# One place fewer in both expert blocks of a macaron layer

## The chip, the cores and the metric

One core of a Trainium2 chip runs the kernel. The metric is the device time of one launch in microseconds (us); lower is better.

## The reference

Sixteen sequences of 256 tokens with 256 features go through a macaron layer: half a feed-forward block, attention, half a feed-forward block. Each feed-forward block sends a token to 2 of 16 experts.

```python
x = L0_attn_x                                       # 16 x 256 x 256
x = x + 0.5 * ffn(layernorm(x), gate_w, gate_up_proj, down_proj)
x = x + attn(layernorm(x), w_qkv, w_out)            # 16 heads of 16, causal
x = x + 0.5 * ffn(layernorm(x), gate_w, gate_up_proj, down_proj)

def ffn(x, gate_w, gate_up_proj, down_proj):        # E = 16, I = 128, TOPK = 2
    p = sigmoid(x @ gate_w.T)
    w, idx = top_k(p / p.sum(-1), 2)
    w = w / w.sum(-1)
    gate, up = split(einsum('th,ehf->etf', x, gate_up_proj))
    y = einsum('eti,eih->eth', silu(gate) * up, down_proj)
    return sum of the two chosen y, weighted by w
```

## The kernel before

The 4096 tokens are 32 tiles (NT) of 128. Each is sent to two experts, which makes 8192 rows, sorted by expert into expert tiles of 128 rows of one expert. With 16 experts that need not fill their last tile, the kernel has `NE_T` = 32 x 2 + 16 = 80 places for expert tiles and works through all of them, filled or not, in both blocks. Every engine runs its own program; they meet in semaphores.

First block. The normalised tokens are stored in DRAM as `normed`. VectorE works out `source`, for each place and row the token that belongs there; a row without a token gets the sum zero and so the constant `middle` (2048). For place j GpSimd fetches the rows into one of four places (`fetch`, L1400), TensorE transposes them (L1556), ScalarE copies them (`evac_in`, L1692), TensorE multiplies by gate and up weights (`gate_up_mm`, L1565), which ScalarE has copied from `wgu_sb` (L1706), ScalarE applies silu (L1696), VectorE multiplies (`gated`, L1827), TensorE multiplies by the down weights (`down_mm`, L1572), and VectorE copies the result out with the place's row numbers beside it (`evac_out`, L1832 and L1833). SyncE stores that to `grouped` (L1118). TensorE does in step j the transposes of j + 1, the gate/up product of j and the down product of j - 1. The row numbers stored beside each row are those to which the last block later gives back rows without a token.

Around the end of the first block VectorE's order is written out: place 76, then the blend of the first two token tiles with their gathered results (MIX, L1033), place 77, their moments (MOMENTS, L1763 to L1048), places 78 and 79, the normalisation for attention (NORM, `an`, L1055), and the last `evac_out`. GpSimd gathers results for the first two pairs of token tiles (`attn_gather`, L444) between and behind its fetches. Attention then takes the 16 sequences in a fixed order; its first steps on GpSimd (`attn_pool`), TensorE (Q of sequence 0, L614) and SyncE wait for `ye_ready` to reach 80 or for the stores of all 80 places.

Last block. Rows are scattered into `grouped` as their routing becomes known, in three classes of token tiles (CUT = 0, 16, 28, 32). SyncE loads the places in an order (`ORDER`) in which the class that is known first comes first (L1155); the steps are the same as above (L1240, L1303, L1250, L1297, L1319, L1331, L1262, copy L1338). GpSimd gives each place's 128 results back to token order by an indirect DMA to `returned` (`give_back`, L1206). SyncE then loads for each token tile t its two results (`load_results`, L1171) into one of six places (LATE), VectorE blends them into the token (`combine`, L1345 and L1347), and SyncE stores the tile (L1160) just before it loads tile t + 6. Ahead of the first tile of each class SyncE waits until enough places have been given back: for t = 0 `DONE_0` = 48, for t = 16 `DONE_1` = 72, for t = 28 all. Blends start behind place 57, in three of four steps (`blended_by`), and those left over follow the last place.

Of the kernel before, what the change touches and what calls it, by code (L numbers as in the profile page):

```python
# [7 lines left out]
U32 = mybir.dt.uint32  # L8
I32 = mybir.dt.int32
ALU = mybir.AluOpType  # L10
# [3 lines left out]
P = 128  # L14


def macaron_block(nc, x_in, w_qkv, w_out, gate_w, gate_up, down, out):
# [18 lines left out]
    SURE_1 = (CUT[2] * P * TOPK - E * (P - 1) - E * P) // P // RING * RING  # L36
    ORDER = list(range(SURE_1)) + list(range(SHARED_T, NE_T)) + list(range(SURE_1, SHARED_T))
    DONE_0 = CUT[1] * TOPK + E
    DONE_1 = CUT[2] * TOPK + E
    W = H + 8  # L40
    PLACES_X = 12
    PLACES_Y = 16
# [31 lines left out]
    with ctx:  # L74
# [247 lines left out]
        def stores(n):  # L322

            return 16 * (n // RING)
# [4 lines left out]

        def returns(r, n):  # L330

            return 16 * (len(range(r, n, PLACES_Y)) + (NE_T // RING if r < RING else 0))

        count = [0]

# [25 lines left out]

        def exists(j):

            return not isinstance(j, int) or 0 <= j < NE_T

        block = ctx.enter_context(nc.Block())

# [765 lines left out]
                    store(r, k)  # L1133

        BLEND_FROM, PASSED_AT, EXPERTS_AT = 57, 8, 14
        blended_by = [j for j in range(BLEND_FROM, NE_T) if j % RING]
        AHEAD = PLACES_X - 2

        def last_sync(sp):

            def load(j):

                p = j % PLACES_X
                if j == 0:
                    sp.wait_ge(at["scoreT_done"], 3 * G * B)
                    for r in range(RING):
                        sp.wait_ge(at[f"gathered{r}"], landed_rows(CUT[1] - RING + r))
                elif j == SURE_0:
                    sp.wait_ge(scattered[0], 16 * TOPK * WIDE[1])
                elif j == SURE_1:  # L1150
                    sp.wait_ge(scattered[1], 16 * TOPK * WIDE[2])
                if j >= PLACES_X:
                    sp.wait_ge(l["xe_transposed"], j - PLACES_X + 1)
                    sp.wait_ge(l["idx_ready"], j - PLACES_X + 1)
                sp.dma_start(xl[p], grouped[(NE_T - 1 - ORDER[j]) * P:(NE_T - ORDER[j]) * P, :]).then_inc(xl_loaded[p], 16)  # L1155

            def store(t):

                sp.wait_ge(l["x_done"], t + 1)
                sp.dma_start(out_tiles[:, t, :], x_sb[:, t, :]).then_inc(stored, 16)  # L1160

            def load_results(t):

                a = sum(t >= c for c in CUT[1:-1])
                if t == CUT[a]:
                    for r in range(PLACES_Y):
                        sp.wait_ge(yl_returned[r], returns(r, (DONE_0, DONE_1, NE_T)[a]))
                if t >= LATE:
                    store(t - LATE)
                first_row = ID_0[a] + (t - CUT[a]) * TOPK * P  # L1170
                sp.dma_start(late[:, t % LATE, :, :], returned[first_row:first_row + TOPK * P, :].rearrange("(p k) h -> p k h", k=TOPK)).then_inc(late_loaded[t % LATE], 16)  # L1171

            loaded = 0
            for j in range(NE_T):
                load(j)
                while loaded < NT and j >= BLEND_FROM + AHEAD - 1 and (loaded < LATE or j >= blended_by[loaded - LATE] + AHEAD):
                    load_results(loaded)
                    loaded += 1
            for t in range(loaded, NT):
                load_results(t)  # L1180
            for t in range(NT - LATE, NT):
                store(t)
            sp.wait_ge(stored, 16 * NT)
# [3 lines left out]
        def last_pool(pool):  # L1187

            def scatter_up_to(t):

                for _ in range(scattered_rows[0], TOPK * t):
                    scatter_next(pool)

            scatter_up_to(CUT[1] + BEFORE_ROOT)
            root_l(pool, B - 1)
            pool.wait_ge(at["scoreT_done"], 3 * G * B)
            segments(2)
            segment_starts(pool, 2)
            scatter_up_to(CUT[2])
            before_row = (2, 0, 1, 0)  # L1200

            def give_back(j):

                pool.wait_ge(l["ye_ready"], j + 1)
                into = returned if j < DONE_0 else returned[0:ID_0[0], :] if j < DONE_1 else returned[0:ID_0[1], :]
                nc.gpsimd.indirect_dma_start(into, bass.IndirectOffsetOnAxis(idx[:, j:j + 1], 0), yl[j % PLACES_Y], None)\  # L1206
                    .then_inc(yl_returned[j % PLACES_Y], 16)

            returned_tiles = 0
            for t in range(CUT[2], NT):  # L1210
                for _ in range(before_row[t - CUT[2]]):
                    give_back(returned_tiles)
                    returned_tiles += 1
                scatter_up_to(t + 1)
            for j in range(returned_tiles, NE_T):
                give_back(j)

        def wait_for_expert(eng, j):
# [4 lines left out]
        def last_tensor(pe):  # L1223
# [39 lines left out]

            transpose_in(0)
            read_expert(0)
            for j in range(NE_T + 1):
                if j + 1 < NE_T:
                    transpose_in(j + 1)
                if j < NE_T:
                    gate_up_mm(j)  # L1270
                if j + 1 < NE_T:
                    read_expert(j + 1)
                if j > 0:
                    down_mm(j - 1)
                else:
                    count_class(pe, 2, bank[4])
                    pe.wait_ge(at["left_ready"], 2 * B)
                    passed_class(pe, 1)
                if j == PASSED_AT:
                    passed_class(pe, 2)  # L1280

        def last_scalar(act):

            expert = [act.alloc_register(f"weight{r}_l") for r in range(2)]

            def read_expert(j):

                if j < NE_T:
                    wait_for_expert(act, j)
                    act.reg_load(expert[j % 2], eid[0:1, j:j + 1])  # L1290

            def weights_in(j):

                u = j % 2
                after(act, l["gu_done"], j - 1)
                e = act.snap(expert[u], min_val=0, max_val=E - 1)
                nc.scalar.copy(wgu_l[u][:, :, :], wgu_sb[:, e, :, :]).then_inc(l["weights_ready"], 1)  # L1297

            def evac_in(j):

                u = j % 2
                act.wait_ge(l["xe_transposed"], j + 1)
                nc.scalar.copy(xeT[:, u, :, :].rearrange("p c n -> p (c n)"), bank[u][:, 0:H]).then_inc(l["xeT_ready"], 1)  # L1303

            for j in range(2):
                read_expert(j)
                weights_in(j)
            read_expert(2)
            odds(act, B - 1)
            nc.scalar.preload_act_table(ACT.Silu)  # L1310
            evac_in(0)
            for j in range(NE_T):
                u = j % 2
                if j > 0 and rows_made[0] < NT:
                    make_row(act)
                if j + 1 < NE_T:
                    evac_in(j + 1)
                act.wait_ge(l["gu_done"], j + 1)
                nc.scalar.activation(silu[:, u, :], bank[2 + u][:, 0:I], ACT.Silu).then_inc(l["silu_ready"], 1)  # L1319
                if j + 2 < NE_T:  # L1320
                    weights_in(j + 2)
                    read_expert(j + 3)

        def last_vector(dve, weights_left):

            def expert_tile(j):

                u = j % 2
                if j < NE_T:
                    dve.wait_ge(l["silu_ready"], j + 1)  # L1330
                    nc.vector.tensor_tensor(hid[:, u, :], bank[2 + u][:, I:2 * I], silu[:, u, :], ALU.mult).then_inc(l["hid_ready"], 1)  # L1331
                    nc.vector.tensor_copy(idx[:, j:j + 1], xl[j % PLACES_X][:, H:H + 1].bitcast(U32)).then_inc(l["idx_ready"], 1)
# [25 lines left out]
                pass  # L1358
            assert tiles < PASSED_AT and tiles + 2 < SURE_0
            combined = 0  # L1360
            for j in range(tiles, NE_T + 1):
                expert_tile(j)
                if j == EXPERTS_AT:
                    experts_of(dve, 2)
# [17 lines left out]
        def first_pool(pool):  # L1382
# [28 lines left out]
                fetch(j)  # L1411
            pool.wait_ge(s["source_ready"], 3)
            begin, apart = DONE + 2 * RING - 1, 6
            for j in range(SURE, NE_T):
                fetch(j)
                if j == begin:
                    stored_up_to(DONE)
# [61 lines left out]
        def first_tensor(pe):  # L1479
# [67 lines left out]

            body = RING
            alone = SURE - 1
            loops = (NE_T - alone - 1) // body  # L1550

            def transpose_in(r, loaded):
                u = r % 2
# [68 lines left out]
            pe.wait_ge(s["eid_ready"], 2)  # L1622
            with pe.Fori(0, loops) as m:
                steps(m, range(alone, alone + body))
            steps(loops, range(alone, NE_T + 1 - loops * body))

        @block.tensor
        def _(pe):
# [14 lines left out]
        def first_scalar(act):  # L1643
# [104 lines left out]
            with act.Fori(rounds, NK - 1) as k:  # L1748
                for r in range(RING):
                    expert_step(k, r)  # L1750
            for r in range(RING):
                expert_step(NK - 1, r)

        @block.scalar
# [30 lines left out]
        def first_vector(dve):  # L1785
# [43 lines left out]
            def evac_out(r, j, k):  # L1829
                dve.wait_ge(s["down_done"], j + 1)  # L1830
                later(dve, ye_stored[r], k, 16, 0)
                nc.vector.tensor_scalar(ye[r][:, H:W].bitcast(U32), ye[r][:, H:W].bitcast(U32), float(RING * P), None, ALU.add)  # L1832
                nc.vector.tensor_copy(ye[r][:, 0:H], bank[6 + r % 2][:, 0:H]).then_inc(s["ye_ready"], 1)  # L1833

            def beside(point):
                j = BESIDE[point]
# [168 lines left out]
            attn_part(dve, MOMENTS, 0, 0)  # L2005
            expert_round(NK - 1, range(2, RING))
            attn_part(dve, NORM, 0, 0)
            expert_round(NK - 1, range(RING, RING + 1))

        @block.vector  # L2010
        def _(dve):
# [38 lines left out]
```

## Time and profile before

| what | us |
|---|---|
| median of 3 runs | 720.78 |
| lowest and highest run | 717.83, 722.32 |
| the profiled execution | 717.37 |
| its span, first to last instruction | 715.6 |
| TensorE busy | 622.0 |
| VectorE busy | 524.0 |
| ScalarE busy | 441.0 |
| GpSimd busy | 409.2 |

The profile is of one execution; starts are us from the first instruction. PE is TensorE's matmul, PEld its weight load, DVE VectorE, ACT ScalarE, POOL GpSimd, SPq the DMA issues of SyncE. L1565 is a line of the kernel. The chain of waits goes back from the last instruction, at each step to what released it.

### The profile page before, as it was taken

How to read it: one execution, taken by the hardware profiler on the slowest of the kernel's cores; microseconds unless marked ns; L12 is line 12 of the kernel's file. 1: busy time of each engine (PE TensorE's matmuls, PEld its weight loads, DVE VectorE, ACT ScalarE, POOL GpSimd, SP SyncE). 2: the span in 40 equal slices, each digit the busy share in tenths (PEclk: the TensorE clock that was granted, in tenths of full speed). 3: DMA queues.
4: the chain of work that ended last, by engine and by line, in shares of the span. 5: the costliest groups of instructions: out<-in, count | busy, mean ns of one | idle time of the engine just before them, and what ended most of it. 6: DMA issues, size and time to landing. Idle time of an engine off the chain costs nothing.

```text
span 715.6 us, 17097 instructions
## 1 busy us (share of the span) xinstructions
PE 622.0 (87%) x5232; PEld 500.0 (70%) x5233; DVE 524.0 (73%) x1657; ACT 441.0 (62%) x1087; POOL 409.2 (57%) x542
## 2 busy tenths in 40 slices
PE   2738999999867999999999989989987699999980
PEld 2527889999745777677777756766664489999970
DVE  6888664444559888788888899898798564444886
ACT  1625467767524767666666665666877686676750
POOL 6205356667554556555555565427776877777770
PEclk9957999999999999999999999999999899999995
DMA  8794355566865444334543433424462546666989
GB/s 265 230 357 132 102 165 173 169 185 177 160 172 159 128 133 119 108 99 129 137 120 109 132 87 104 121 78 133 139 222 74 195 147 215 204 187 202 375 306 316
DMA packets 96919, 121.02 MB, mean 169 GB/s; under 512 B 12352, under 2 KB 83280, under 8 KB 96848
## 3 DMA queue, kind: packets, MB, share of 16 engines
q1 hardware_dynamic: 82992, 81.82, 37.2%
q0 software_dynamic: 13824, 38.29, 19.0%
q8 instruction: 38, 0.62, 0.4%
q14 instruction: 33, 0.27, 0.1%
q10 hardware_dynamic: 32, 0.02, 0.0%
HBM read 51.99 MB, written 38.34 MB: 126 GB/s over the span
## 4 chain that ended last, share of the span: by engine, by line
PE 62%; DVE 18%; POOL 5%; ACT 5%; DMA 4%; issue 4%; DVEq 0%; SPq 0%; ACTq 0%; POOLq 0%
PE bank L1250 10%; PE bank L1565 8%; PE bank L614 7%; PE bank L1262 4%; PE bank L690 4%; PE bank L1572 4%; PE bank L623 4%; PE bank L710 4%; DVE mx L1070 4%; PE bank L669 2%; PE bank L1240 2%; PE bank L1556 2%; ACT pr L819 2%; POOL pr L536 2%; DMA spare<-normed,source 2%
## 5 line engine op out<-in xcount | busy, mean ns | idle before, releaser
L1070 DVE TENSOR_REDUCE mx<-bank 128x2 f32<-128x512 f32 (+1 forms) x192 | 125.9, 683 | 10.7 <-PE bank L646 7.3
L1400 POOL DMA_INDIRECT spare<-normed,source x80 | 76.6, 957 | 78.2 <-PE bank L1556 47.1
L819 ACT ACTIVATE pr<-bank 128x512 f32<-128x512 f32 x192 | 101.4, 610 | 26.1 <-PE bank L669 13.8
L536 POOL TENSOR_SCALAR_AFFINE_SELECT pr<-pr 128x512 f32<-128x512 f32 x112 | 69.9, 647 | 43.2 <-ACT pr L819 42.6
L1206 POOL DMA_INDIRECT returned<-shared,source x80 | 78.0, 976 | 24.4 <-issue 18.0
L1250 PE MATMUL bank<-xeT,shared 128*128 128x128 f32 x640 | 86.7, 279 | 5.2 <-ACT xeT L1303 5.2
L1565 PE MATMUL bank<-xeT,shared 128*128 128x128 f32 x640 | 87.0, 280 | 0.1
L1250 PEld LDWEIGHTS bank<-xeT,shared 128*128 128x128 f32 x640 | 79.8, 196 | 5.5 <-issue 5.4
L1565 PEld LDWEIGHTS bank<-xeT,shared 128*128 128x128 f32 x640 | 80.0, 196 | 0.5 <-issue 0.5
L444 POOL DMA_INDIRECT gathered_rows<-grouped,slot x64 | 68.9, 1076 | 14.9 <-issue 12.1
L1827 DVE TENSOR_TENSOR act_rows<-bank,act_rows 128x128 f32<-128x128 f32 x80 | 23.3, 292 | 59.2 <-ACT act_rows L1696 58.8
L614 PE MATMUL bank<-anT,wqk 128*128 128x256 f32 x256 | 60.6, 381 | 1.8 <-ACT anT L780 1.8
L690 PE MATMUL bank<-pr,v_sb 128*32 128x256 f32 (+1 forms) x1024 | 54.9, 332 | 6.7 <-POOL pr L536 4.8
L1331 DVE TENSOR_TENSOR act_rows<-bank,act_rows 128x128 f32<-128x128 f32 x80 | 23.2, 290 | 50.0 <-ACT act_rows L1319 50.0
L451 POOL TENSOR_TENSOR rstd<-var,minus_half 128x2 f32<-128x2 f32 x16 | 12.0, 750 | 83.1 <-DVE var L1048 83.1
L614 PEld LDWEIGHTS bank<-anT,wqk 128*128 128x128 f32 x256 | 46.3, 190 | 7.7 <-ACT anT L780 2.6
L690 PEld LDWEIGHTS bank<-pr,v_sb 128*32 128x32 f32 x1024 | 26.9, 109 | 34.0 <-issue 13.1
L1262 PE MATMUL bank<-wd_sb,act_rows 128*128 x160 | 48.7, 387 | 1.4 <-DVE act_rows L1331 1.4
L1572 PE MATMUL bank<-wd_sb,act_rows 128*128 x160 | 49.1, 389 | 0.4 <-DVE act_rows L1827 0.2
L1297 ACT COPY shared<-wgu_sb 128x512 f32 x80 | 48.8, 612 | 0.1
L1706 ACT COPY shared<-wgu_sb 128x512 f32 x80 | 48.7, 610 | 0.0
L1696 ACT ACTIVATE act_rows<-bank 128x128 f32<-128x128 f32 x80 | 22.2, 277 | 40.6 <-PE bank L1565 40.6
(349 smaller groups left out, 1506.3 us busy)
## 6 DMA issues: line engine op xcount, KB each, us to landing
shared<-parts SPq DMA_DIRECT2D x154, 128.0 KB
grouped<-pr SPq DMA_DIRECT2D x80, 132.0 KB
spare<-grouped SPq DMA_DIRECT2D x80, 132.0 KB, 2.7
spare<-parts SPq DMA_DIRECT2D x70, 128.0 KB
shared<-returned SPq DMA_DIRECT2D x32, 256.0 KB, 5.5
normed<-shared SPq DMA_DIRECT2D x8, 512.0 KB, 3.3
wgu_sb<-_L_ffn_gate_up_proj_dram SPq DMA_DIRECT2D x8, 512.0 KB, 8.8
wd_sb<-in_L_ffn_down_proj_dram SPq DMA_DIRECT2D x8, 512.0 KB
```

The lines of the kernel that those rows point to most:

```text
L444: nc.gpsimd.indirect_dma_start(got[r][j], None, results, bass.IndirectOffsetOnAxis(slot[:, t, j:j + 1], 0))\
L536: nc.gpsimd.affine_select(out=m, in_=m, compare_op=ALU.is_ge, fill=0.0, base=0, pattern=[[0, 4], [1, P]], channel_multiplier=-1).then_inc( ...
L614: last = nc.tensor.matmul(dst[:, e * S:(e + 1) * S], wqk[:, c, x, e, :], anT[:, c, :], start=(c == 0), stop=(c == HC - 1))
L690: last = nc.tensor.matmul(bankC[j * VW:(j + 1) * VW, cols + kt * P:cols + S], v_sb[b % 2][:, kt, 4 * n + j, :], rhs, start=(kt == 0), stop ...
L819: nc.scalar.activation(dst.rearrange("p h n -> p (h n)"), bank[n % 3][:, :], ACT.Exp).then_inc(at["exp_ready"], 1)
L1070: nc.vector.tensor_reduce(mx[:, u, h0:h0 + nh], bank[3 + n % 2][:, :].rearrange("p (h k) -> p h k", h=nh), AX.X, ALU.max).then_inc(at["max ...
L1206: nc.gpsimd.indirect_dma_start(into, bass.IndirectOffsetOnAxis(idx[:, j:j + 1], 0), yl[j % PLACES_Y], None)\
L1250: last = nc.tensor.matmul(bank[2 + u][:, h * P:(h + 1) * P], wgu_l[u][:, c, h * I:(h + 1) * I], xeT[:, u, c, :], start=(c == 0), stop=(c = ...
L1262: nc.tensor.matmul(bank[6 + u][:, 0:H], hid[:, u, :], wd_sb[:, e, :], start=True, stop=True).then_inc(l["down_done"], 1)
L1400: nc.gpsimd.indirect_dma_start(xe[r], None, normed, bass.IndirectOffsetOnAxis(source[:, j:j + 1], 0)).then_inc(xe_loaded[r], 16)
L1565: last = nc.tensor.matmul(bank[2 + u][:, h * P:(h + 1) * P], wgu_tile[u][:, c, h * I:(h + 1) * I], xeT[:, u, c, :], start=(c == 0), stop=( ...
L1572: nc.tensor.matmul(bank[6 + u][:, 0:H], hid[:, u, :], wd_sb[:, e, :], start=True, stop=True).then_inc(s["down_done"], 1)
```

## The change

A new constant `USED` = 79 takes the place of `NE_T` = 80 wherever places are worked through: in all loops of both blocks, in the waits on returned places, and in the list after which blends may stand. `DONE_1` falls by one, to 71. Sizes of buffers, DRAM tensors and tables still go by 80. In the first block SyncE still stores 80 places: for place 79 VectorE only advances the row numbers (`number_out`), and the rest of what is stored is left from place 75.

```diff
+    USED = NE_T - 1
-    DONE_1 = CUT[2] * TOPK + E
+    DONE_1 = CUT[2] * TOPK + E - 1
...
         def returns(r, n):
-            return 16 * (len(range(r, n, PLACES_Y)) + (NE_T // RING if r < RING else 0))
+            return 16 * (len(range(r, n, PLACES_Y)) + len(range(r, USED, RING)) * (r < RING))
...
         def exists(j):
-            return not isinstance(j, int) or 0 <= j < NE_T
+            return not isinstance(j, int) or 0 <= j < USED
...
-        blended_by = [j for j in range(BLEND_FROM, NE_T) if j % RING]
+        blended_by = [j for j in range(BLEND_FROM, USED) if j % RING]
...
-                        sp.wait_ge(yl_returned[r], returns(r, (DONE_0, DONE_1, NE_T)[a]))
+                        sp.wait_ge(yl_returned[r], returns(r, (DONE_0, DONE_1, USED)[a]))
...
-            for j in range(NE_T):
+            for j in range(USED):
                 load(j)
...
-            for j in range(returned_tiles, NE_T):
+            for j in range(returned_tiles, USED):
                 give_back(j)
...
-            for j in range(SURE, NE_T):
+            for j in range(SURE, USED):
                 fetch(j)
...
-            loops = (NE_T - alone - 1) // body
+            loops = (USED - alone - 1) // body
...
-            steps(loops, range(alone, NE_T + 1 - loops * body))
+            steps(loops, range(alone, USED + 1 - loops * body))
...
-            for r in range(RING):
+            for r in range(USED - (NK - 1) * RING):
                 expert_step(NK - 1, r)
...
+            def number_out(r, j):
+                dve.wait_ge(ye_stored[r], stores(j))
+                nc.vector.tensor_scalar(ye[r][:, H:W].bitcast(U32), ye[r][:, H:W].bitcast(U32), float(RING * P), None, ALU.add)\
+                    .then_inc(s["ye_ready"], 1)
...
             expert_round(NK - 1, range(2, RING))
             attn_part(dve, NORM, 0, 0)
-            expert_round(NK - 1, range(RING, RING + 1))
+            number_out(USED % RING, USED)
```

The same replacement stands in the loops of TensorE, ScalarE and VectorE of the last block.

## Rows read from the trace of the kernel before

**Rows 1.** The chain that ended last, its share of the span by engine.
```profile
PE 62%; DVE 18%; POOL 5%; ACT 5%; DMA 4%; issue 4%; DVEq 0%; SPq 0%; ACTq 0%; POOLq 0%
```
**Rows 2.** Windows: stretch, us, busy by engine, granted clock, DMA share, GB/s.
```profile
180.00:185.00 5.00, 3.63 (x29) 3.13 (x28) 1.98 (x9) 2.66 (x8) 2.39 (x3) 1.00 1.00 148
```
**Rows 3.** The chain in order of time around the first block's end: start, us.
```profile
172.44 0.89 PE bank L1565 x8
...
173.99 0.89 PE bank L1565 x8
...
178.31 6.06 DMA spare<-normed,source
...
185.12 7.12 DMA spare<-normed,source
```
**Rows 4.** The fetches of the first block, line L1400, all 80.
```profile
DMA to landing us min/median/max: 2.7/3.2/7.1
```
**Rows 5.** Instructions in order of time, 172 to 205: start, us, engine, line.
```profile
186.81 0.94 POOL L1400 DMA_INDIRECT spare<-normed,source  x1 [0.74 <-PE bank L1556]
...
190.32 0.44 PE L1556 MATMUL bank<-ident,spare 128*128 128x128 f32 x2 [0.71 <-DMA spare<-normed,source]
...
192.00 0.29 DVE L1827 TENSOR_TENSOR act_rows<-bank,act_rows 128x128 f32<-128x128 f32 x1 [1.78 <-ACT act_rows L1696]
...
192.29 0.44 PE L1556 MATMUL bank<-ident,spare 128*128 128x128 f32 x2 [0.20 <-DMA spare<-normed,source]
...
192.61 0.87 DVE L1033 SCALAR_TENSOR_TENSOR mix<-gathered_rows,weight,x_sb 128x256 f32<-128x256 f32 x2
...
195.94 0.28 DVE L1827 TENSOR_TENSOR act_rows<-bank,act_rows 128x128 f32<-128x128 f32 x1
...
196.37 0.69 PE L1572 MATMUL bank<-wd_sb,act_rows 128*128 x2
...
197.18 0.42 DVE L1833 COPY pr<-bank 128x256 f32<-128x256 f32 x1
...
197.26 0.69 PE L1572 MATMUL bank<-wd_sb,act_rows 128*128 x2 [0.20 <-DVE act_rows L1827]
197.51 0.73 DVE L1055 TENSOR_SCALAR an<-x_sb,moment,rstd 128x256 f32<-128x256 f32 x2
...
198.23 0.42 DVE L1833 COPY pr<-bank 128x256 f32<-128x256 f32 x1
```
**Rows 6.** Start of attention: one window, and three rows in order of time.
```profile
209.00:210.00 1.00, 1.00 (x3) 0.28 (x1) 0.14 (x2) 0.00 (x0) 0.73 (x1) 0.50 0.55 153
...
199.69 3.72 PE L614 MATMUL bank<-anT,wqk 128*128 128x256 f32 x16 [0.68 <-ACT anT L780]
...
206.64 3.42 PE L623 MATMUL bank<-wv,anT 128*128 128x272 f32 x8 [3.23 <-DVE left L1060]
...
223.34 2.00 PE L623 MATMUL bank<-wv,anT 128*128 128x272 f32 x8
```
**Rows 7.** SyncE from 640: one wait (total, times, longest), one store.
```profile
SPq L1167 <- DMA returned<-shared,source: 9.5, 2, 7.7
...
689.89 0.34 SPq L1160 DMA_DIRECT2D out_dram<-x_sb  x1
```
**Rows 8.** GpSimd's returns of places 70, 71 and 79.
```profile
685.79 0.96 POOL L1206 DMA_INDIRECT returned<-shared,source  x1 [0.30 <-issue]
687.05 0.96 POOL L1206 DMA_INDIRECT returned<-shared,source  x1 [0.30 <-issue]
...
697.37 1.03 POOL L1206 DMA_INDIRECT returned<-shared,source  x1 [0.30 <-issue]
```
**Rows 9.** VectorE's copy of place 71.
```profile
684.12 0.41 DVE L1338 COPY shared<-bank 128x256 f32<-128x256 f32 x1
```
**Rows 10.** Windows before the last wait ends.
```profile
675.00:680.00 5.00, 5.00 (x41) 4.70 (x41) 4.08 (x15) 3.50 (x11) 3.78 (x5) 1.00 1.08 403
...
685.00:690.00 5.00, 5.00 (x40) 4.60 (x39) 4.49 (x15) 3.44 (x11) 3.78 (x5) 1.00 0.52 197
```

More of the change, by code:

```diff
@@ L1265, in last_tensor @@
             read_expert(0)
-            for j in range(NE_T + 1):
-                if j + 1 < NE_T:
+            for j in range(USED + 1):
+                if j + 1 < USED:
                     transpose_in(j + 1)
-                if j < NE_T:
+                if j < USED:
                     gate_up_mm(j)
-                if j + 1 < NE_T:
+                if j + 1 < USED:
                     read_expert(j + 1)
@@ L1286, in read_expert @@
             def read_expert(j):
-                if j < NE_T:
+                if j < USED:
                     wait_for_expert(act, j)
@@ L1311, in last_scalar @@
             evac_in(0)
-            for j in range(NE_T):
+            for j in range(USED):
                 u = j % 2
@@ L1315, in last_scalar @@
                     make_row(act)
-                if j + 1 < NE_T:
+                if j + 1 < USED:
                     evac_in(j + 1)
@@ L1319, in last_scalar @@
                 nc.scalar.activation(silu[:, u, :], bank[2 + u][:, 0:I], ACT.Silu).then_inc(l["silu_ready"], 1)
-                if j + 2 < NE_T:
+                if j + 2 < USED:
                     weights_in(j + 2)
@@ L1328, in expert_tile @@
                 u = j % 2
-                if j < NE_T:
+                if j < USED:
                     dve.wait_ge(l["silu_ready"], j + 1)
@@ L1360, in last_vector @@
             combined = 0
-            for j in range(tiles, NE_T + 1):
+            for j in range(tiles, USED + 1):
                 expert_tile(j)
```

## The prediction

> **What bounds the kernel now.** I read the chain of waits first. TensorE holds most of it [rows 1], so a tile that disappears looks like a tile's worth of TensorE time. How much that is, the chain shows inside either expert block: the gate/up matmuls of one tile start at 172.44 and those of the next at 173.99, 1.55 us apart, with the down product and the transposes between them and no gap [rows 3]. Two blocks lose one tile each, so 2 x 1.55 = 3.1 us is the gain that the change would have if both blocks were TensorE-bound to their last tile. The rest of the reading is whether they are, because a tile taken from the end of a block is worth what its end waits for, not what its middle costs.
>
> **The end of the first block isn't TensorE-bound.** The chain leaves TensorE at 178.31 and stands on two fetches, 6.06 and 7.12 us long [rows 3], where a fetch in this kernel usually lands 3.2 us after its issue [rows 4]. In 180 to 185 us the 16 DMA engines are busy all the time (share 1.00) and move only 148 GB/s [rows 2], so their packets are slow, not many. The code offers a reason: an unfilled slot of `source` holds zero plus `middle`, so a tile that no token reaches reads row 2048 of `normed` 128 times. Counting the routing of the inputs as drawn, 24 + 16 + 31 = 71 of the 80 tiles hold tokens and tiles 71 to 79 hold none; the slow fetches are of these. That one hot row makes them slow is my inference. What the trace gives is the order: tile 77's transposes start at 190.32 when its fetch lands, tile 78's at 192.29 [rows 5], 1.97 us apart instead of 1.55.
>
> Who carries the end from there? On VectorE, `gated` of tile 76 starts at 192.00 as soon as tile 77's late fetch lets TensorE go on. Behind it `expert_round` has the blend of attention tile pair 0 (192.61), its moments, and only then `gated` of tile 78 (195.94, ends 196.22). TensorE's down product of tile 78 starts 0.15 us later at 196.37, `evac_out` of 78 copies at 197.18, and the normalisation `an` that begins the attention starts at 197.51 [rows 5]. The blend and the moments fill VectorE between those two `gated`.
>
> **The end of the last block is a queue of transfers.** After tile 79 the chain is loads of returned rows, blends and stores. SyncE waits 7.7 us for returned rows in one piece, then stores tile 10 at 689.89 and goes on with the load of result tile 16 [rows 7]. That wait stands in `load_results`: the first tile of class 1 (t = 16) waits until tiles 0 to `DONE_1` - 1 = 71 have been given back. From then to the end of the span 715.6 - 689.89 = 25.7 us pass, in which loads, blends and stores follow each other through six places (`LATE`). Before the wait ends the DMA engines have room (0.52 busy in 685 to 690, against 1.08 in 675 to 680) [rows 10], so an earlier end of this wait starts the queue earlier.
>
> And what ends the wait? The return of tile 71 is issued by GpSimd at 687.05 [rows 8], though VectorE had copied that tile at 684.12 to 684.53 [rows 9]. GpSimd is 2.5 us behind and issues returns 1.26 us apart (685.79, 687.05), not 1.55 [rows 8].
>
> **The change, part by part.**
>
> First block, removed: one fetch on GpSimd (186.81, 0.94 us), two transposes, four gate/up matmuls, one down product, the three ScalarE steps and two VectorE copies of tile 79. `gated` of tile 76, 77 and 78, the blend, the moments and the down product of 78 stay where they are. The one item ahead of `an` that goes is `gated` of 79, and VectorE would wait there anyway, for the down product of 78 that runs from 196.37 to 197.06. The gate/up matmuls of 79 also stand ahead of that down product on TensorE, but without them it would still wait for `hid` of 78, ready at 196.22. So `an` moves by 0, at most by the 0.15 us between. Fetch 79 was issued when 77 and 78 were in flight and starts behind them on its queue; if it took some of their room, freeing that could bring 77 and 78 in earlier. Bounds: 0, and 1.55 us if the block were TensorE-bound after all. I take 0.1, since the rows of the chain on both sides of `an` belong to work that stays.
>
> First block, added: `number_out`, one copy-sized instruction of 8 columns, after `an`; it takes the place of the evacuation at 198.23 [rows 5] and is shorter, so `ye_ready` reaches 80 some 0.3 us earlier. GpSimd's attention start, the store of tile 79's row numbers on SyncE and the first Q matmul wait for that count; the Q matmuls start at 199.69 [rows 6], behind the normalisation, not behind the count, so this is worth 0. The cover is about 1 us; without it the step would cost its 0.2 us. The four gathers of attention pair 1, queued on GpSimd behind fetch 79, issue about 1.2 us earlier; nothing up to `an` waits for them. The loop of TensorE runs 15 rounds and five steps written out, not 16 and two: the same matmuls.
>
> Attention: nothing is touched; it shifts as a whole with `an`.
>
> Last block, removed: load, transposes, matmuls, copy and return of tile 79. Tiles 0 to 78 keep their order and times. `DONE_1` falls to 71, so load 16 waits for the return of tile 70, which GpSimd issued 687.05 - 685.79 = 1.26 us before that of 71. The same eight returns are still to come at that moment (71 to 78 instead of 72 to 79), the same 16 loads and 22 stores, so I let the whole tail move by 1.26 us. The last tiles' own wait (t = 28, all returns) is no bound: the last return is issued at 697.37 [rows 8], and load 28 only comes some 7 us later. One blend moves from between two tiles to behind the last one; VectorE gets tile 79's product and copy off its hands in the same place, and in this stage waits for transfers, so I put it at 0, and at 0.5 us if VectorE should turn out to be what is late. Bounds for this block: 1.55 us if returns were paced by TensorE, and 0.3 if the transfers of the tail were already as dense as they can be.
>
> A rule of the skill would price the first block otherwise. The Trainium skill, "DMA: Bandwidth & Descriptors", section "Anatomy of one DMA — SWDGE (gpsimd) path", gives a GpSimd DMA a fixed 2.0 us plus its bytes at 436 GB/s; for 128 KB an estimate of 2.3 us. By that no fetch would be late with four in flight, the block would be TensorE-bound, and its tile would be worth the full pitch, as in the first rival. The 7.12 us of the trace speak against it here.
>
> **Sum.** 0.1 + 1.26 = about 1.3 us. The profiled execution took 717.37 us with a span of 715.6 (1.8 us lie around it), and would take 716.1. It is the fastest of the runs shown; against the median of 720.78 the forecast is 720.78 - 1.3 = 719.5 us. The three runs before lie 4.5 us apart and 1% is 7.2 us, about what a measurement of this kernel can tell from no change; the predicted gain is 0.2%.
>
> **Rivals.**
>
> *Both tiles count in full.* The late fetches are an accident of this execution, or dropping one frees the others. Then 1.55 + 1.55 = 3.1 us, and up to 0.7 us more for the 260 KB of the last tile's load and return at the 403 GB/s of 675 to 680 [rows 10]: 717.7 to 717.0. For it: the whole middle of both blocks. Against it: rows 3 and 5 at the first end and the 1.26 us pace of rows 8 at the second.
>
> *The tail gives it back.* The queue from 690 on is full, so starting it earlier only lengthens its transfers: 0 to 0.5 us gained, 720.8 to 720.3. For it: a DMA share above 1 in 675 to 680 [rows 10]. Against it: the share of 0.52 just before the wait ends.
>
> *Slower: TensorE's clock falls one step earlier.* At the change of stage TensorE has almost no slack of work: the granted clock is at its lower level (0.50, that is 1.2 GHz) in 209 to 210, after an idle stretch, and the eight V matmuls at 206.64 take 3.42 us where the same eight take 2.00 at 223.34 [rows 6]. Without tile 79 TensorE stops at 197.06 instead of 197.95 [rows 5], ahead of the Q and K matmuls (16 in 3.72 us). If the clock falls before these, they take 3.72 x 3.42 / 2.00 = 6.4 us, 2.6 more, all on the chain: 1.3 lost in sum, 722.1. It decides from the point at which the fall comes before about 202 us. The Trainium skill, "TensorE: Matmul & The Clock Gate", section "What's actually happening", says that the low level is the default and activity releases it, which is the direction of this rival. The Q and K matmuls of the trace ran at the high level and only the V matmuls behind the longer pause at the low one, so it gets a small chance.
>
> *It doesn't do what it says.* A place that still counts 80 tiles would leave the time at 720.8. I find none: all steps, waits and returns go by `USED`.
>
> **How the numbers follow.** Forecast 0.52, both in full 0.2, given back 0.13, slower by the clock 0.12, no effect 0.03. The forecast's 719.5 with half of the 4.5 us of spread on either side is 717.3 to 721.7; the range takes in the fuller gain (717.0) with most of that spread below it, and the slower case (722.1) above: 715.2 to 722.5. No case reaches 7.2 us by itself, so the chances of faster or slower by over 1% are only what a disturbed median leaves: 0.02 each, and 0.96 within 1%.
>
> **What would show it.** In the profile after: the late fetches are still there, and `an` starts within 0.3 us of 197.5; SyncE's long wait before load 16 ends 1.2 to 1.4 us earlier than 689.9 (less any shift of the first block), and from there to the end of the span it is still 25 to 26 us; GpSimd still returns every 1.26 us. I am wrong if `an` starts 1 us or more earlier, if the stretch after the wait becomes longer, or if the granted clock is 0.50 in the Q matmuls.

## The result and the profile after

The changed kernel is slower: median 722.74 us (22 runs, 717.70 to 725.68) against 720.06 us (22 runs, 714.79 to 724.41), ratio 1.0049 with a 95% interval of 1.0027 to 1.0071. The forecast was 1.3 us faster. The time moved the other way, by more than its interval, and is above the upper end of the stated range (722.5). A ratio leaves out runs more than 1.5% above the fastest of their kernel; medians and means take all runs.

In the end of the first block the same work stays in the way as forecast. The first fence is the changed kernel in order of time, the rows that answer to [rows 5] and [rows 6]: start, us, engine, line (one line further down than before).

```profile
192.61 0.87 DVE L1039 SCALAR_TENSOR_TENSOR x_sb<-gathered_rows,weight,mix 128x256 f32<-128x256 f32 x2
...
195.24 0.28 DVE L1828 TENSOR_TENSOR act_rows<-bank,act_rows 128x128 f32<-128x128 f32 x1
...
195.67 0.69 PE L1573 MATMUL bank<-wd_sb,act_rows 128*128 x2 [0.76 <-DVE act_rows L1828]
...
196.81 0.73 DVE L1056 TENSOR_SCALAR an<-x_sb,moment,rstd 128x256 f32<-128x256 f32 x2
...
197.69 1.09 PE L591 MATMUL bank<-ident,an 128*128 128x128 f32 x4 [1.33 <-DVE an L1056]
...
199.45 6.09 PE L615 MATMUL bank<-anT,wqk 128*128 128x256 f32 x16 [0.67 <-ACT anT L781]
...
208.19 3.53 PE L624 MATMUL bank<-wv,anT 128*128 128x272 f32 x8 [2.65 <-DVE left L1061]
211.52 0.73 DVE L1056 TENSOR_SCALAR an<-x_sb,moment,rstd 128x256 f32<-128x256 f32 x2 [0.86 <-POOL rstd L452]
```

The down product of 78 still waits for `hid` of 78, and `an` comes at 196.81 instead of 197.51, more than the 0.3 us that the prediction allowed; how much of that is the change, the averages further down show. Then the 16 Q and K matmuls take 6.09 us instead of 3.72 [rows 6]. Ahead of them TensorE pauses 0.76, 1.33 and 0.67 us; at the same three places of the kernel before it was 0.20 [rows 5], 0.43 (row at 198.39 below) and 0.68 us. From `an` of the first pair to `an` of the second pass 14.71 us; in the kernel before it was 12.46 (197.51 to the row at 209.97 below). The second fence is the kernel before, these two rows and a window of it; the third has windows of the changed kernel (granted clock, DMA share and GB/s are the last three columns).

```profile
198.39 0.63 PE L590 MATMUL bank<-ident,an 128*128 128x128 f32 x4 [0.43 <-DVE an L1055]
...
209.97 0.73 DVE L1055 TENSOR_SCALAR an<-x_sb,moment,rstd 128x256 f32<-128x256 f32 x2 [0.86 <-POOL rstd L451]
...
202.00:204.00 2.00, 1.41 (x7) 0.90 (x5) 0.98 (x2) 1.24 (x3) 1.39 (x3) 1.00 0.41 107
```

```profile
198.00:200.00 2.00, 1.33 (x5) 0.87 (x4) 0.00 (x0) 0.58 (x1) 1.57 (x6) 0.50 0.35 124
...
202.00:204.00 2.00, 2.00 (x6) 1.55 (x6) 0.12 (x1) 0.58 (x1) 1.25 (x2) 0.50 0.34 104
204.00:206.00 2.00, 1.54 (x7) 0.98 (x5) 1.32 (x3) 1.04 (x2) 0.00 (x0) 0.93 0.53 139
...
420.00:430.00 10.00, 7.17 (x73) 4.03 (x71) 9.64 (x21) 4.65 (x13) 7.10 (x10) 0.81 0.19 52
430.00:440.00 10.00, 10.00 (x79) 7.01 (x78) 7.67 (x20) 5.33 (x15) 2.17 (x3) 0.85 0.43 123
```

TensorE's granted clock stands at 0.50, its lower level of 1.2 GHz, through nearly all of Q and K, and rises only at their end (0.93 in 204 to 206). It was 1.00 there before. In this execution it falls again in the second half of attention, as the two lowest rows show; the profiled execution before has 1.00 in both of these windows.

The last block goes as forecast: the last wait is shorter, and what follows it is not longer. The next fence is SyncE's long wait, its store and GpSimd's returns of places 70, 71 and 78 in the changed kernel, which answer to [rows 7] and [rows 8].

```profile
SPq L1168 <- DMA returned<-shared,source: 8.1, 3, 6.3
...
697.18 0.34 SPq L1161 DMA_DIRECT2D out_dram<-x_sb  x1
...
694.41 0.96 POOL L1207 DMA_INDIRECT returned<-shared,source  x1 [0.30 <-issue]
695.68 0.96 POOL L1207 DMA_INDIRECT returned<-shared,source  x1 [0.30 <-issue]
...
704.62 0.96 POOL L1207 DMA_INDIRECT returned<-shared,source  x1 [0.30 <-issue]
```

The longest wait is 6.3 us instead of 7.7 [rows 7]. The store leaves 2.77 us after the return of place 70 was issued; before, it left 2.84 us after that of place 71 [rows 7, 8]. From the store to the end of the span it is 722.4 - 697.18 = 25.2 us, against 25.7. The late fetches are there as before, in the chain of the changed kernel too; its second row here is the first half of Q and K:

```profile
182.53 6.96 DMA spare<-normed,source
...
199.45 3.79 PE bank L615 x8
```

### The profile page after: what moved, and what is told of

Read it like the earlier page. It is cut to its first block, busy times and chain, and to the rows that moved or that the text cites. A ratio compares the mean times of both kernels' runs of the same rounds, so it can differ in the third digit from the quotient of the medians.

```text
span 722.4 us, 17008 instructions
## 1 busy us (share of the span) xinstructions
PE 631.1 (87%) x5208; PEld 504.7 (70%) x5209; DVE 524.8 (73%) x1652; ACT 440.0 (61%) x1081; POOL 407.3 (56%) x540
## 4 chain that ended last, share of the span: by engine, by line
PE 58%; DVE 13%; POOL 9%; ACT 5%; issue 5%; DMA 5%; SPq 4%; DVEq 0%; POOLq 0%; ACTq 0%
PE bank L1566 8%; PE bank L615 7%; PE bank L1251 6%; PE bank L691 5%; POOL grouped L481 4%; PE bank L1573 4%; PE bank L711 4%; PE bank L624 4%; PE bank L670 3%; PE bank L1263 3%; DVE mx L1071 3%; ACT pr L820 3%; PE bank L644 2%; PE bank L1557 2%; POOL pr L537 2%
## 5 line engine op out<-in xcount | busy, mean ns | idle before, releaser
L1251 PE MATMUL bank<-xeT,shared 128*128 128x128 f32 x632 | 85.3, 279 | 5.3 <-ACT xeT L1304 5.3
L1566 PE MATMUL bank<-xeT,shared 128*128 128x128 f32 x632 | 86.0, 280 | 0.1
L1251 PEld LDWEIGHTS bank<-xeT,shared 128*128 128x128 f32 x632 | 78.5, 195 | 5.7 <-issue 5.5
L1566 PEld LDWEIGHTS bank<-xeT,shared 128*128 128x128 f32 x632 | 79.1, 197 | 0.6 <-issue 0.5
L615 PE MATMUL bank<-anT,wqk 128*128 128x256 f32 x256 | 63.0, 392 | 1.8 <-ACT anT L781 1.8
L691 PE MATMUL bank<-pr,v_sb 128*32 128x256 f32 (+1 forms) x1024 | 56.8, 341 | 6.4 <-POOL pr L537 4.5
L615 PEld LDWEIGHTS bank<-anT,wqk 128*128 128x128 f32 x256 | 48.0, 197 | 8.6 <-ACT anT L781 2.7
L1573 PE MATMUL bank<-wd_sb,act_rows 128*128 x158 | 48.3, 388 | 1.0 <-DVE act_rows L1828 0.8
L1263 PE MATMUL bank<-wd_sb,act_rows 128*128 x158 | 47.8, 384 | 1.4 <-DVE act_rows L1332 1.4
L808 ACT COPY oT<-bank 128x256 f32<-128x256 f32 x64 | 24.0, 375 | 38.3 <-PE bank L691 38.1
```

Of the source, the lines that this page charges most:

```text
L615: last = nc.tensor.matmul(dst[:, e * S:(e + 1) * S], wqk[:, c, x, e, :], anT[:, c, :], start=(c == 0), stop=(c == HC - 1))
L691: last = nc.tensor.matmul(bankC[j * VW:(j + 1) * VW, cols + kt * P:cols + S], v_sb[b % 2][:, kt, 4 * n + j, :], rhs, start=(kt == 0), stop ...
L1251: last = nc.tensor.matmul(bank[2 + u][:, h * P:(h + 1) * P], wgu_l[u][:, c, h * I:(h + 1) * I], xeT[:, u, c, :], start=(c == 0), stop=(c = ...
L1263: nc.tensor.matmul(bank[6 + u][:, 0:H], hid[:, u, :], wd_sb[:, e, :], start=True, stop=True).then_inc(l["down_done"], 1)
L1566: last = nc.tensor.matmul(bank[2 + u][:, h * P:(h + 1) * P], wgu_tile[u][:, c, h * I:(h + 1) * I], xeT[:, u, c, :], start=(c == 0), stop=( ...
L1573: nc.tensor.matmul(bank[6 + u][:, 0:H], hid[:, u, :], wd_sb[:, e, :], start=True, stop=True).then_inc(s["down_done"], 1)
```

## The experiments

Sequence 0 is the first that attention takes, sequence 1 the second. Theory A: the work that place 79 gave TensorE was off the path but kept its clock up; without it the clock falls ahead of Q and K of sequence 0, which are on the path. Rival B: the loss is in the last block (the moved blend, the earlier queue). Rival C: the clock's later falls come by their phase, any shift of the work moves them, and the end of the first block isn't the place. Rival D: another part of place 79 in the first block costs it (gathers issued earlier, steps written out, VectorE's order). Each timed kernel has 12 runs.

**1. Only the last block leaves place 79 out.**

```diff
-    USED = NE_T - 1
+    USED = NE_T - 0
+    USED_L = NE_T - 1
...
```

`USED_L` replaces `USED` throughout the last block.

> Only the last block leaves place 79 out; the first block works through 80 as before. Theory A (the clock falls at the end of the first block because TensorE stops earlier there): this part is innocent, 1.3 to 1.8 us faster than before, ratio about 0.998, and the Q and K matmuls of sequence 0 take 3.7 us at the high clock. Rival B (the loss is in the last block: the moved blend, the earlier load queue): slower, ratio about 1.005, with the tail after SyncE's long wait over 27 us.

Ratio 0.9965 (0.9933 to 0.9997), median 717.5 us, a little more gain than A expected, and Q and K of sequence 0 take 3.72 us in its profile. Rival B is out: this half is a gain.

**2. Only the first block leaves it out** (`USED` = 79, `USED_L` = 80).

> Only the first block leaves place 79 out. Theory A: all of the loss is here and the gain of the last block is missing, so slower than the full change: ratio 1.006 to 1.008 to before, with the Q and K matmuls of sequence 0 at the low clock (6.1 us). Rival B: ratio 0.999 to 1.000.

Ratio 1.0057 (1.0022 to 1.0092), median 723.83 us, Q and K 5.41 us:

```profile
200.03 5.41 PE L616 MATMUL bank<-anT,wqk 128*128 128x256 f32 x16 [0.68 <-ACT anT L782]
```

All of the loss is in this half. It is a little below the range that A gave, with the range inside the interval. From `an` to `an` it is 13.50 us here, so the 14.71 us of the changed kernel aren't needed for the loss.

**3. The full change with 12 filling matmuls around the change of stage.**

```diff
+        def keep_busy(n):
+            for _ in range(n):
+                nc.tensor.matmul(bank[4][:, 0:P], ident[:, :], ident[:, :], start=True, stop=True)
...
+                    if isinstance(j, int) and j == USED:
+                        keep_busy(3)
                     if exists(j - 1):
                         down_mm((r - 1) % 2, j - 1, expert_of(r - 1))
...
                 if kind == NORM:
+                    if b == 0:
+                        keep_busy(6)
                     after(pe, at["an_ready"], 2 * b + 2)
...
                     last.then_inc(at["an_transposed"], 1)
+                    if b == 0:
+                        keep_busy(3)
```

> The full change, and 12 matmuls of the identity into an unused bank on TensorE at the end of the first block (3 before the down product of 78, 6 before the transposes of the attention's first tile pair, 3 behind them), some 2.7 us of work without any other effect. Theory A: the clock stays high until Q and K are through (3.7 us for the 16), the loss goes and the gains of the blocks show: ratio 0.996 to 0.999. Rival B, or a cost of the written-out steps on TensorE: no better than the full change, 1.004 to 1.007. Rival C (the clock's falls elsewhere in the attention, at 224, 420 to 440, 470, 520 to 580 us of the changed kernel, carry the loss and come with any shift of the work): Q and K faster but the total still 1.002 to 1.005.

Ratio 0.9993 (0.9952 to 1.0034). Q and K are back at the high clock:

```profile
195.44 1.50 PE L583 MATMUL bank<-ident 128*128 128x128 f32 x12
196.84 0.66 PE L598 MATMUL bank<-ident,an 128*128 128x128 f32 x4
197.33 0.83 PE L583 MATMUL bank<-ident 128*128 128x128 f32 x6
198.17 3.72 PE L624 MATMUL bank<-anT,wqk 128*128 128x256 f32 x16
```

The ratio lies just outside A's range, and the interval holds A's range, a part of C's, and no change: for the place it speaks through its profile, not through its time.

**4. The kernel before with 5 such matmuls** (2 ahead of the transposes, 3 behind).

> The kernel before with 5 such matmuls at the same place (2 before the transposes, 3 behind them). Theory A: the kernel before mostly has the high clock there already, so little changes: ratio 0.996 to 1.000. Rival C: the time moves with the shift of the clock's falls, either way by up to 3 us.

Ratio 1.0007 (0.9973 to 1.0041): nothing that can be told from no change, and just outside A's range. Where Q and K of sequence 0 already had the high clock, no gain from filling shows.

**5. The first block without place 79, but with its TensorE work.** 2, 4 and 2 matmuls on the identity stand where place 79 had its transposes, gate/up and down products; on top of experiment 2:

```diff
+                    elif j == USED - 1:
+                        keep_busy(2)
                     if exists(j):
                         gate_up_mm(r, j)
+                    else:
+                        keep_busy(4)
...
+                    if isinstance(j, int) and j == USED:
+                        pe.wait_ge(s["ye_ready"], USED - 1)
+                        keep_busy(2)
```

> Only the first block leaves place 79 out, but TensorE does the matmuls that place 79 had, on the identity into an unused bank and at the same places of its program: 2 ahead of the gate/up product of 78, 4 ahead of the down product of 78, 2 behind it. Fetch, ScalarE's and VectorE's steps of place 79 stay out. Theory A (the missing TensorE work lets the clock fall ahead of Q and K): the loss of the first block's part goes, ratio 0.998 to 1.002 to before, against 1.0057 without these matmuls, with Q and K of sequence 0 in about 3.7 us. Rival D (the loss comes from another part of place 79, the earlier gathers, the steps written out, or VectorE's order): still 1.004 to 1.007.

Ratio 0.9994 (0.9958 to 1.0031), against 1.0057 without these matmuls, and Q and K at the high clock:

```profile
195.15 0.61 PE L1484 MATMUL bank<-ident 128*128 128x128 f32 x4
196.64 0.63 PE L592 MATMUL bank<-ident,an 128*128 128x128 f32 x4 [0.88 <-DVE an L1057]
197.94 3.72 PE L616 MATMUL bank<-anT,wqk 128*128 128x256 f32 x16 [0.68 <-ACT anT L782]
```

Fetch, gathers, ScalarE, VectorE and the written-out steps are as in experiment 2. D's range was 1.004 to 1.007 and lies above the interval; the intervals of 2 and 5 just overlap (1.0022 and 1.0031).

**6. The filling of 3, and 22 matmuls more behind Q and K** (13 ahead of V of sequence 0, 6 and 3 around the transposes of sequence 1).

> The full change with the 12 matmuls of the first filling, and 13 more ahead of the V product of sequence 0 (into its pause of 3.2 us), 6 ahead of the transposes of sequence 1 and 3 behind them. Theory A: the clock stays high through V of sequence 0, which takes 2.0 instead of 3.5 us, so 1.0 to 2.0 us faster than the first filling: ratio 0.995 to 0.998. Rival C (later falls come by their phase and take it back): 0.998 to 1.002.

Ratio 0.9966 (0.9922 to 1.0011), in A's range, with the interval reaching into C's; the means of all runs, 718.99 and 720.60 us, give 0.998. V took 2.1 us instead of 3.5, but `an` to `an` 12.39 us, as with a slow V in experiment 3 (12.40). So the slow V of [rows 6] doesn't hold up the next `an`, and A's reason, that V would give the gain, is not shown. The intervals of 3 and 6 overlap.

**7. Experiment 1 with filling** (2 and 3 at the change of stage, then as in 6).

> 80 places in the first block, 79 in the last, with 5 filling matmuls at the change of stage, 13 ahead of V of sequence 0 and 9 around the transposes of sequence 1. Theory A: the gain of the last block (0.9965 without filling) and 1 to 2 us for V: ratio 0.993 to 0.997. Rival C: 0.995 to 0.999, no better than without filling.

Ratio 0.9967 (0.9931 to 1.0002): in A's range and in C's, and no better than 0.9965 without filling, as C had it.

**8. The kernel before, TensorE's products of place 79 in the first block cut to 8 columns.** Of the four gate/up matmuls two are left, of 8 columns; the transposes stay. Place 79 holds no token.

```diff
-                for h in range(2):
+                thin = isinstance(j, int) and j == NE_T - 1
+                for h in range(1 if thin else 2):
...
+                        if thin:
+                            last = nc.tensor.matmul(bank[2 + u][:, 0:8], wgu_tile[u][:, c, 0:I], xeT[:, u, c, 0:8],
+                                                    start=(c == 0), stop=(c == HC - 1))
+                            continue
...
+                w = 8 if isinstance(j, int) and j == NE_T - 1 else H
...
```

> The kernel before with all 80 places in both blocks, but TensorE's products of place 79 in the first block cut to 8 columns (place 79 holds no token, so the result is not touched); its fetch, transposes, ScalarE's and VectorE's steps, waits and counts stay. Theory A: this alone brings the low clock to Q and K more often: ratio 1.001 to 1.006, mean granted clock 0.003 to 0.01 lower than before. Rival D: 0.998 to 1.000.

Ratio 1.0019 (0.9983 to 1.0055), in A's range, with D's inside the interval, and Q and K at 3.72 us in its profile. The time is inconclusive. The profile is against A's wording: cutting the columns while transposes, waits and a late small down product stay does not bring the fall here. Q and K of sequence 1 take 5.40 us in it, but such a fall comes in the kernel before too (9 to 12).

**9 to 12. Both kernels profiled twice more.**

> The changed kernel once more, for a second profile. Theory A: the clock falls between the end of the first block and the V matmuls of sequence 0, early enough to slow Q and K (16 matmuls over 4.5 us instead of 3.7) in most executions of this kernel. Rival C: Q and K are as often fast as slow here, and the loss is spread over later falls.

> As the run before: Theory A has Q and K of sequence 0 over 4.5 us in at least one of the two; Rival C makes two fast ones as likely as not.

> The kernel before once more, for a second profile. Theory A: Q and K of sequence 0 take 3.7 us at the high clock, and the normalisation that begins the attention starts 16.0 to 16.3 us after the transposes of place 73, against 15.0 to 15.5 in the changed kernel.

> As the run before: theory A has Q and K of sequence 0 at the high clock, 3.7 us for the 16 matmuls, and rival C a slow pair in one of the two.

Q and K of sequence 0, the changed kernel twice, then the kernel before twice:

```profile
198.83 5.99 PE L615 MATMUL bank<-anT,wqk 128*128 128x256 f32 x16 [0.68 <-ACT anT L781]
```

```profile
199.32 5.77 PE L615 MATMUL bank<-anT,wqk 128*128 128x256 f32 x16 [0.68 <-ACT anT L781]
```

```profile
196.73 3.72 PE L614 MATMUL bank<-anT,wqk 128*128 128x256 f32 x16 [0.68 <-ACT anT L780]
```

```profile
198.28 3.72 PE L614 MATMUL bank<-anT,wqk 128*128 128x256 f32 x16 [0.68 <-ACT anT L780]
```

A holds for the clock at sequence 0. What was expected of `an` missed: it came 14.8 and 15.4 us after the transposes of place 73 in the two profiles of the kernel before, not 16.0 to 16.3, and 15.1 and 15.6 us in those of the changed kernel. The end of the block differs from one execution to the next: from the transposes of 73 to those of 79 the first profile of the kernel before has 12.55 us, these two 11.21 and 11.61.

The same two profiles show what the first one doesn't. In the kernel before Q and K of sequence 1 can be the slow ones (6.43 us instead of 3.72), and then they are on the chain. The rows are of its second profile: the chain, the transposes of sequence 2, and `an` of sequence 0.

```profile
209.60 6.43 PE bank L614 x16
...
226.47 0.60 PE L590 MATMUL bank<-ident,an 128*128 128x128 f32 x4
...
194.55 0.73 DVE L1055 TENSOR_SCALAR an<-x_sb,moment,rstd 128x256 f32<-128x256 f32 x2
```

From `an` of sequence 0 to the transposes of sequence 2 the three profiles of the kernel before take 27.89, 31.92 and 31.93 us, those of the changed kernel 31.81, 32.01 and 31.45. So the slow Q and K of sequence 0 are not a loss that an execution of the kernel before always escapes: two of three lose as much at the next sequence. From `an` of sequence 0 to the first gate/up product of the last block it is 371.1 us on average before and 377.3 in the changed kernel; of these 6.2 us only 1.2 are in that first stretch, and the rest comes later in the attention.

**13. The full change with the TensorE work of place 79 kept** (the edit of 5 on the changed kernel).

> The full change, and TensorE does the matmuls that place 79 of the first block had, on the identity into an unused bank and at the same places (2, 4 and 2 of them, as in the run with place 79 left out of the first block alone). Theory A: the gains of the blocks (1.3 to 1.5 us) without the loss: ratio 0.996 to 0.999 to before, 0.992 to 0.996 to the changed kernel. Rival C: the clock's later falls make it no better than before: 0.999 to 1.003.

Ratio 0.9958 (0.9917 to 1.0000), median 717.76 us; Q and K of sequence 0 take 3.72 us in its profile, those of sequence 1 6.31. The ratio leaves out three of its twelve runs and two of the 23 before; the means of all runs, 719.04 and 720.60 us, give 0.998, also in A's range. It is better than the changed kernel's 1.0049 with intervals that don't touch. That it beats the kernel before isn't shown: no change stands at the edge of the interval, and C's range (from 0.999) reaches into it.

**14. The full change with filling only behind Q and K** (the 22 matmuls of 6).

> The full change with filling matmuls only behind Q and K of sequence 0: 13 ahead of its V product and 9 around the transposes of sequence 1; nothing at the end of the first block. Theory A: Q and K stay at the low clock, 2.3 us lost there, the falls at V and at Q of sequence 1 are filled: ratio 1.000 to 1.004. If the later falls carry the loss (rival C), they start behind the filling and the ratio is that of the filling at all three places, 0.996 to 0.999.

Ratio 1.0002 (0.9967 to 1.0037), Q and K at the low clock:

```profile
200.24 5.93 PE L624 MATMUL bank<-anT,wqk 128*128 128x256 f32 x16 [0.68 <-ACT anT L792]
```

In A's range, though the interval reaches into C's, and overlaps those of the changed kernel and of 6. The ratio lies half way between these two; how the loss divides between Q and K (14.71 - 12.46 = 2.25 us, 0.3%, up to the next `an`) and the pauses behind them isn't shown.

**All runs by their mean granted clock.** Each run has a time and a mean granted clock. A line through all runs, each kernel with its own mean, falls by 4.5 us per 0.01. The numbers in the first column are the experiments.

| kernel | runs | mean clock | runs at 0.950 or less | mean us | by that line at 0.950 |
|---|---|---|---|---|---|
| before (all its runs of experiments 1 to 8, 13, 14) | 93 | 0.9534 | 34 | 720.3 | 721.9 |
| changed | 22 | 0.9450 | 19 | 722.8 | 720.5 |
| 1, last block only | 12 | 0.9549 | 2 | 718.1 | 720.3 |
| 2, first block only | 12 | 0.9462 | 10 | 723.8 | 722.1 |
| 3, changed, filled | 12 | 0.9511 | 6 | 719.9 | 720.4 |
| 4, before, filled | 12 | 0.9545 | 3 | 719.6 | 721.7 |
| 5, first block, TensorE work kept | 12 | 0.9532 | 5 | 719.9 | 721.3 |
| 6, changed, filled further | 12 | 0.9554 | 5 | 719.0 | 721.4 |
| 7, last block only, filled | 12 | 0.9574 | 3 | 718.6 | 722.0 |
| 8, before, thin products | 12 | 0.9507 | 6 | 722.7 | 723.0 |
| 13, both, TensorE work kept | 12 | 0.9523 | 5 | 719.0 | 720.1 |
| 14, changed, filled late | 12 | 0.9525 | 5 | 720.1 | 721.2 |

By that line, at one clock, the changed kernel is 1.4 us faster than before, the last block's half 1.6 us, the first block's half 0.2 us slower. Its lower clock is worth (0.9534 - 0.9450) x 450 = 3.8 us; less 1.4 us, that gives the 2.4 us between the means. This divides the difference up and doesn't prove the parts: by the same line 7 is 1.7 us slower than 1 and 8 is 1.1 us slower than before, differences as large as the gain, which no row explains. What stands without the line is that without the TensorE work of place 79 and without filling the mean clock is lowest (0.9450 and 0.9462; all others 0.9507 to 0.9574).

## Why the prediction was wrong, step by step

**The step that failed** is the chance of the rival "TensorE's clock falls one step earlier", and with it the value of 0 for the TensorE work of place 79. The prediction gave this case 0.12 because the "Q and K matmuls of the trace ran at the high level and only the V matmuls behind the longer pause at the low one". That was true of one trace with place 79 in it, and said nothing about one without. Without that work, and with nothing in its place, Q and K were at the low clock in all five profiles (the changed kernel three times, experiments 2 and 14: 5.41 to 6.09 us); with 80 places or with matmuls in its place they took 3.72 us in all eleven. And with that work put back, and nothing else of place 79, the loss went: 0.9994 instead of 1.0057 (experiments 5 and 2), 0.9958 instead of 1.0049 (13 and the changed kernel). So the missing TensorE work is the cause. The matmuls were off the path, but leaving them out changed the clock of the next stage.

**The price of that rival** was 2.6 us for Q and K; in the three profiles of the changed kernel `an` to `an` grew by 2.25 us, in experiment 2 by 1.04. Its sum (1.3 us slower) is short of what was measured (2.7 us by the medians, 3.5 by the ratio), and it held no later falls. In the profiled execution V of sequence 1 at 224.97 took 3.59 us instead of 2.00 and the clock fell again between 420 and 580. Experiment 1 shows that these later falls are not tied to Q and K of sequence 0: its profile, which is of the slowest of its runs, has them (0.74 in 420 to 430) behind a Q and K at 3.72 us, and its median is low all the same. How the missing work brings more of them, and why an execution has them, isn't settled; rival C may hold for that part of the way.

**The first block at 0.1 us** is not contradicted: from the transposes of place 73 to `an` it is 15.8 us on average over the seven profiles with 80 places there (14.8 to 16.2) and 15.6 over the nine with 79 (15.0 to 16.0). The difference of 0.2 is inside the scatter of the late fetches, and far from the 1.55 us of "Both tiles count in full", which is out.

**The last block at 1.26 us** held. The store behind SyncE's wait leaves 123.6 us after the block's first gate/up product over the seven profiles with 80 places there, and 122.6 over the nine with 79, and from that product to the end of the span it is 149.1 and 147.6 us: 1.0 and 1.5 us. Experiment 1 has a gain in its time too (0.9965), so "The tail gives it back", with 0 to 0.5 us, doesn't fit.

**The late fetches** came again. The Trainium skill, "DMA: Bandwidth & Descriptors", section "Anatomy of one DMA — SWDGE (gpsimd) path", would have them at an estimated 2.3 us; the trace has 6.96 us in the changed kernel too, and the measurement decides. That one hot row makes them slow stays an inference; no run took it away.

**The clock itself.** The Trainium skill, "TensorE: Matmul & The Clock Gate", section "What's actually happening", has the low level as the default that activity releases. Experiments 2 and 5 agree: Q and K take 5.41 us without and 3.72 us with eight matmuls whose results nobody reads. In the one profile of experiment 8 cutting columns alone left Q and K of sequence 0 at 3.72 us.

## What to carry to other kernels

Before dropping matmuls that end a stage off the path, look at the granted clock and TensorE's pauses in the first matmuls of the next stage, and price these at the lower clock as part of the forecast, not as a rare case. Profile both kernels more than once: one profile of the kernel before showed no fall at sequence 1, two others did. A kernel whose runs spread over 10 us with their clock can hide a gain of 1 us or turn it round: list each run's clock beside its time, and take a comparison at equal clock as a hint. If the work is gone and the clock goes with it, try a few matmuls into an unused bank at the same place; here they brought the clock of Q and K back (experiments 3, 5 and 13).

## What the runs showed of the hardware that was not expected

The programs of experiments 2 and 5 differ on TensorE by eight small matmuls in the last steps of the first block; one runs most of its Q and K at 1.2 GHz (5.41 us), the other all of it at 2.4 GHz (3.72 us). The pauses ahead of the slow Q and K were short: 1.33 us is the longest in the changed kernel's profile from 176 us on. A V product at 3.5 us instead of 2.1 didn't delay the next `an` (experiments 3 and 6), while slow Q and K delayed it by 2.25 us in the changed kernel. And the 35 executions of the kernel before that ran beside experiments 5 to 8 differ in mean granted clock from 0.942 to 0.963, with 10 us between them.
